# The first head group's scores: four bursts of 32-row products in place of a stacked operand

## The edit

All 16 units of the first group are scored directly from `kq_parts`, so its stack is no longer made, and the first transfers into a stack are those of group 1. The units of this group are taken by row tile: four successive units are the four heads with the same 128 query rows, where before two query blocks of one head followed each other. A burst scores four units: hi x hi of the four heads, then the second product of each, then the third. It writes four banks, the three score banks and `o_bank`, and waits until the four units before it have all been read. The first burst stands where units 0 to 2 were scored; the others come two steps before their first unit is turned. `o_bank` no longer holds the q projection of group 1 at the start, which goes to `chunk_bank0`; the first V chunk moves from step 0 to step 1. ScalarE does two exponentials ahead of the high part of that q, and VectorE three maxima ahead of its low part, the first of them ahead of the low part of k.

```diff
+BLOCK_PARTS = [(K_HI, Q_HI), (K_LO, Q_HI), (K_HI, Q_LO)]
-DIRECT = 4
+DIRECT = UNITS_G
+BURST_AHEAD = 2
 CHUNKS = [
-    ((0, 0, 0), 'v', 0, 0, 1),
+    ((1, 1, 1), 'v', 0, 0, 1),
...
-    a, n2 = divmod(r, PER_HALF)
+    if u < DIRECT:
+        n2, a = divmod(r, A)
+    else:
+        a, n2 = divmod(r, PER_HALF)
...
-        first_bank = [chunk_bank[0], turn_bank[0], chunk_bank[1], turn_bank[1], o_bank]
+        first_bank = [chunk_bank[0], turn_bank[0], chunk_bank[1], turn_bank[1], chunk_bank[0]]
...
+        def bank_of(u):
+            if u < DIRECT:
+                return (score_bank + [o_bank])[u % A]
+            return score_bank[u % SCORE_BANKS]
...
-            stack(0, 0)
-            load_rest()
             stack(0, 1)
+            load_w(7)
+            load_bias(bo_rows, bo, bo_loaded)
+            for t in range(G):
+                load_x(1, t)
             load_resid(0)
...
+            def direct(u, n):
+                b, g, half, a, n2, t = unit(u)
+                own, (k_part, q_part) = slice(HD * a, HD * a + HD), BLOCK_PARTS[n]
+                return pe.matmul(bank_of(u)[:, :], kq_parts[own, 0, q_part, t * P:(t + 1) * P], kq_parts[own, 0, k_part, :],
+                                 start=(n == 0), stop=(n == len(BLOCK_PARTS) - 1), tile_position=(HD * a, 0))
+
+            def burst(first):
+                pe.wait_ge(kq_lo_ready, 2)
+                wait(pe, max_done, first)
+                for n in range(len(BLOCK_PARTS)):
+                    for u in range(first, first + A):
+                        last = direct(u, n)
+                        if n == len(BLOCK_PARTS) - 1:
+                            last.then_inc(scores_done, 1)
...
-            for u in range(SCORES_AHEAD):
-                scores(u)
+            burst(0)
...
             for s in range(TOTAL):
-                if s + SCORES_AHEAD < TOTAL:
+                if s + BURST_AHEAD < DIRECT and (s + BURST_AHEAD) % A == 0:
+                    burst(s + BURST_AHEAD)
+                if DIRECT <= s + SCORES_AHEAD < TOTAL:
                     scores(s + SCORES_AHEAD)
...
# ScalarE
-            exponential(0)
+            for u in range(AHEAD):
+                exponential(u)
             chunk("q", 1, 0, first_bank[4])
-            for u in range(1, AHEAD):
-                exponential(u)
...
# VectorE
             w_low_part(3)
+            row_max(0)
             for (kind, index), bank in zip(FIRST_CHUNKS[2:4], first_bank[2:4]):
                 chunk(kind, index, 0, bank)
-            row_max(0)
+            for u in range(1, AHEAD + 1):
+                row_max(u)
             for (kind, index), bank in zip(FIRST_CHUNKS[4:], first_bank[4:]):
                 chunk(kind, index, 0, bank)
-            for u in range(1, AHEAD):
-                row_max(u)
 
             for s in range(TOTAL):
-                if s + AHEAD < TOTAL:
+                if AHEAD < s + AHEAD < TOTAL:
                     row_max(s + AHEAD)
```

More of the change, by code:

```diff
@@ L138, in unit, with column @@
     half, r = divmod(r, UNITS_H)
-    a, n2 = divmod(r, PER_HALF)
+    if u < DIRECT:
+        n2, a = divmod(r, A)
+    else:
+        a, n2 = divmod(r, PER_HALF)
     return b, g, half, a, n2, half * PER_HALF + n2
+def column(u):
+    b, g, half, a, n2, t = unit(u)
+    return b * UNITS + g * UNITS_G + half * UNITS_H + a * PER_HALF + n2
 def vector_takes(u):
@@ L167, in before_in_bank @@
             return kind, index, b
-    return ("k", bank, 0)
+    return ("k", 1, 0) if bank else ("q", 1, 0)
 def wait(engine, semaphore, count):
@@ L281, in sum_cols, with stack_count @@
             return slice(halves[0] * HN, (halves[-1] + 1) * HN)
+        def stack_count(b, g):
+            return 16 * BLOCKS * (b + 1 if g else b)
+        def bank_of(u):
+            if u < DIRECT:
+                return (score_bank + [o_bank])[u % A]
+            return score_bank[u % SCORE_BANKS]
         def heads(ap):
@@ L331, in stack @@
                 n = G * b + g
-                wait(sp, scores_done, UNITS_G * (n + 1 - STACK_SLOTS))
+                if n > STACK_SLOTS:
+                    sp.wait_ge(scores_done, UNITS_G * (n + 1 - STACK_SLOTS))
                 sp.wait_ge(kq_lo_ready, 2 * n + 2)
-                order = (2, 3, 0, 1) if (b, g) == (0, 0) else range(A)
-                for a in order:
+                for a in range(A):
                     own = slice(HD * a, HD * a + HD)
@@ L341, in stack @@
                                      kq_parts[own, n % KQ_SLOTS, parts].bitcast(F32)).then_inc(stack_loaded[g][a], 16)
-                    if between and a == order[1]:
+                    if between and a == 1:
                         between()
@@ L598, in scores @@
                 wait(pe, max_done, u + 1 - SCORE_BANKS)
[L599 to L610, removed]
+                rows = slice(t * P, (t + 1) * P)
+                pe.wait_ge(stack_loaded[g][a], stack_count(b, g))
+                slot = (G * b + g) % STACK_SLOTS
+                pe.matmul(bank_of(u)[:, :], q_stack[:, slot, a, rows], k_stack[:, slot, a, :], start=True, stop=True).then_inc(scores_done, 1)
             def turn_p(u):
@@ L634, in weigh_v @@
                     if i == 0:
-                        bank_free(("q", 1, 0))
+                        pe.wait_ge(max_done, DIRECT)
                 for a in range(A):
@@ L738, in exponential @@
                 act.wait_ge(max_done, u + 1)
-                nc.scalar.activation(p_rows[:, u % SLOTS, :], p_rows[:, u % SLOTS, :], ACT.Exp, bias=neg_max[:, u:u + 1],
-                                     scale=-1.0, accum_out=row_sum[:, u:u + 1]).then_inc(exp_done, 1)
+                nc.scalar.activation(p_rows[:, u % SLOTS, :], p_rows[:, u % SLOTS, :], ACT.Exp, bias=neg_max[:, column(u):column(u) + 1],
+                                     scale=-1.0, accum_out=row_sum[:, column(u):column(u) + 1]).then_inc(exp_done, 1)
             def chunk(kind, index, b, bank):
@@ L748, in chunk @@
                         before, g = divmod(n - KQ_SLOTS, G)
-                        for a in range(A):
-                            act.wait_ge(stack_loaded[g][a], 16 * BLOCKS * (before + 1))
-                        act.wait_ge(scores_done, DIRECT)
+                        if n == KQ_SLOTS:
+                            act.wait_ge(scores_done, DIRECT)
+                        else:
+                            for a in range(A):
+                                act.wait_ge(stack_loaded[g][a], stack_count(before, g))
                         act.wait_ge(lin_done, n + 1 - KQ_SLOTS)
@@ L831, in row_max @@
                 dve.wait_ge(scores_done, u + 1)
-                nc.vector.tensor_tensor_reduce(p_rows[:, u % SLOTS, :], score_bank[u % SCORE_BANKS][:, :], adj_rows[:, t, :], -1.0, BIG,
-                                               ALU.add, ALU.min, neg_max[:, u:u + 1]).then_inc(max_done, 1)
+                nc.vector.tensor_tensor_reduce(p_rows[:, u % SLOTS, :], bank_of(u)[:, :], adj_rows[:, t, :], -1.0, BIG,
+                                               ALU.add, ALU.min, neg_max[:, column(u):column(u) + 1]).then_inc(max_done, 1)
             def w_low_part(i):
```

## The program it belongs to

```python
# x (16, 512, 384), adj (16, 512, 512), 12 heads of 32
q = (x @ Wq.T).reshape(B, N, 12, 32)
k = (x @ Wk.T).reshape(B, N, 12, 32)
v = (x @ Wv.T + bv).reshape(B, N, 12, 32)
a = einsum('bnhd,bmhd->bhnm', q, k) * 384 ** -0.5 + adj[:, None]
pad_mask = all(a == 0, axis=-1)
a = softmax(where(pad_mask[..., None], -inf, a), axis=-1)   # nan_to_num
o = einsum('bhnm,bmhd->bnhd', a, v).reshape(B, N, 384)
return layernorm(x + o @ Wo.T + bo)
```

## Baseline

| | before |
|---|---|
| time, median of 3 | 164.81 us (164.36 to 165.16) |
| profiled execution, its span | 164.3 us |
| TensorE busy | 154.2 us (94%) |
| VectorE busy | 127.9 us (78%) |
| ScalarE busy | 121.8 us (74%) |
| chain that ended last: PE, DMA | 85%, 8% |
| transfers into `kq_stack` | 72 of 128.0 KB, 3.1 us each to landing |
| `score_bank` products of 96 rows | 92, 440 ns each |

### Its profile

One profiled execution on the slowest core, in us unless ns is written; L12 is line 12 of the kernel. 1 busy time (PEld: TensorE's weight loads), 2 busy tenths in 40 slices (PEclk: granted clock), 3 DMA queues, 4 the chain that ended last, 5 costly groups with the idle time before them and its releaser, 6 DMA issues.

```text
span 164.3 us, 3454 instructions; the slowest of 8 cores (160.3 to 164.3 us)
## 1 busy us (share of the span) xinstructions
PE 154.2 (94%) x1023; PEld 115.7 (70%) x1023; DVE 127.9 (78%) x329; ACT 121.8 (74%) x293; POOL 51.5 (31%) x92
## 2 busy tenths in 40 slices
PE   7699959999999999999999999999999999999960
PEld 2277749988846888747886759984778855868760
DVE  0457464989898999736978938998979997898793
ACT  3457448789866999986999968987979976897200
POOL 2004202200999285100052000951002881173112
PEclk9999996999999999999999999999999999999995
DMA  4897999991169502658509730004940111001022
GB/s 162 189 279 204 225 269 225 253 221 57 16 218 212 133 4 51 141 150 190 178 6 249 173 91 0 0 4 91 205 93 0 48 47 55 0 2 48 4 96 96
DMA packets 10674, 19.23 MB, mean 117 GB/s; under 512 B 1696, under 2 KB 4768, under 8 KB 10656
## 3 DMA queue, kind: packets, MB, share of 16 engines
q1 hardware_dynamic: 10656, 19.01, 45.9%
HBM read 8.00 MB, written 1.57 MB: 58 GB/s over the span
## 4 chain that ended last, share of the span: by engine, by line
PE 85%; DMA 8%; SPq 2%; ACT 2%; DVE 1%; issue 1%; POOLq 0%; POOL 0%; ACTq 0%
PE turn_bank L621 27%; PE chunk_bank L513 22%; PE score_bank L610 14%; PE o_bank L641 14%; DMA kq_stack<-kq_parts 4%; DMA x_cols<-x_t 3%; PE score_bank L513 3%; PE chunk_bank L592 2%; PE chunk_bank L567 1%; PE chunk_bank L544 1%; SPq L340 1%; PE turn_bank L544 1%; SPq L302 1%; POOLq L179 0%; DVE kq_parts L854 0%
## 5 line engine op out<-in xcount | busy, mean ns | idle before, releaser
L739 ACT ACTIVATE p_rows<-p_rows,neg_max 128x512 f32<-128x512 f32 x96 | 68.7, 717 | 11.0 <-DVE neg_max L832 10.6
L832 DVE CUSTOM_DVE_ANT_0 p_rows<-score_bank,adj_rows 128x512 f32<-128x512 f32 x96 | 64.1, 683 | 3.5 <-PE score_bank L610 3.4
L621 PEld LDWEIGHTS turn_bank<-ident,p_rows 128*128 128x128 f32 x384 | 46.0, 142 | 19.9 <-ACT p_rows L739 9.5
L621 PE MATMUL turn_bank<-ident,p_rows 128*128 128x128 f32 x384 | 59.3, 277 | 0.0
L610 PE MATMUL score_bank<-kq_stack 96*128 96x512 f32 x92 | 40.4, 440 | 1.8 <-DMA kq_stack<-kq_parts 1.8
L787 ACT ACTIVATE pt<-turn_bank 128x512 f32<-128x512 f32 x52 | 30.7, 591 | 11.6 <-PE turn_bank L621 10.6
L971 DVE COPY pt<-turn_bank 128x512 f32<-128x512 f32 x44 | 30.2, 687 | 7.6 <-PE turn_bank L621 7.1
L641 PE MATMUL o_bank<-pt,v_rows 128*32 128x512 f32 (+1 forms) x224 | 23.5, 537 | 0.0
L610 PEld LDWEIGHTS score_bank<-kq_stack 96*128 96x128 f32 x92 | 17.7, 192 | 3.0 <-issue 2.1
L739 ACT ACTIVATION_READ_ACCUMULATOR p_rows<-p_rows,neg_max 128x1 f32 x96 | 18.2, 190 | 0.0
L456 POOL TENSOR_TENSOR ot_lo<-o_cols,ot_hi 128x512 fp32r<-128x512 f32 x3 | 3.9, 1292 | 31.6 <-ACT ot_hi L778 31.6
(11 more groups left out here) (111 smaller groups left out, 210.4 us busy)
## 6 DMA issues: line engine op xcount, KB each, us to landing
kq_stack<-kq_parts SPq DMA_DIRECT2D x72, 128.0 KB, 3.1
adj_rows<-adj SPq DMA_DIRECT2D x8, 256.0 KB, 5.4
x_cols<-x_t SPq DMA_DIRECT2D x6, 256.0 KB, 7.8
resid<-x SPq DMA_DIRECT2D x2, 768.0 KB, 5.1
out<-resid SPq DMA_DIRECT2D x8, 192.0 KB, 1.9
pt<-w SPq DMA_DIRECT2D x6, 192.0 KB, 6.8
pt<-w SPq DMA_DIRECT2D x1, 576.0 KB, 8.8
resid<-w SPq DMA_DIRECT2D x1, 576.0 KB, 6.6
```

Source lines behind the costliest of these rows:

```text
L621: last = pe.transpose(turn_bank[u % TURN_BANKS][:, m * P:(m + 1) * P], p_rows[:, u % SLOTS, m * P:(m + 1) * P], ident[:, :])
L739: nc.scalar.activation(p_rows[:, u % SLOTS, :], p_rows[:, u % SLOTS, :], ACT.Exp, bias=neg_max[:, u:u + 1], scale=-1.0, accum_out=row_sum[ ...
L832: nc.vector.tensor_tensor_reduce(p_rows[:, u % SLOTS, :], score_bank[u % SCORE_BANKS][:, :], adj_rows[:, t, :], -1.0, BIG, ALU.add, ALU.mi ...
```

## Timing with the edit

New time over old: 0.994, so faster.

The changed kernel takes 163.87 us (median of 19 runs, 163.44 to 166.01), against 164.81 us for the kernel before, 19 runs too. The ratio is 0.994, with a 95% interval of 0.991 to 0.997. It is faster by 0.6%, about 1 us, where 3.7 us were forecast. 163.87 us also lies outside the range of 159.6 to 162.9.

What follows compares the result with a forecast made beforehand. TensorE was taken as the bound, stalled early by the first stack: 4.3 us saved by the fifth unit, less 0.6 us for lost lead, leaves 3.7 us off 164.81 us, so 161.1 us, range 159.6 to 162.9.

Steps and rivals of the forecast that it cites:

- The stall of 1.80 us as the kernel's state: Before unit 4, TensorE stands still 1.80 us for the first stack; without it the fifth unit comes 4.3 us earlier.
- The clock of 0.57 as the lower level "for about half that stretch": From 24 to 28 us the granted clock of 0.57 was read as the lower level for about half that stretch.
- the sum: Start of the kernel: fifth unit turned at 23.5 instead of 27.78 us, 4.3 us earlier; less 0.6 us, 3.7 us remain.
- That late stacks matter at all: At unit 4: the first stack's transfers take 7.27 us and TensorE waits for them; the change takes this stack away.
- The bursts at 0.8 to 1.1 us: First group's scores: twelve products alternating over four row tiles take 0.8 to 1.1 us, the price of four stacked products.
- the rival that row tiles don't overlap: First group: 48 products cost 11.0 us instead of about 5.5, kernel ends at 166 us; slower by over 0.5% got 0.05.
- "TensorE's work stays about the same": First group: three products a unit in place of one leave TensorE's total work about unchanged.
- 0.6 us given back through the lost lead: First group: each burst needs its four banks empty, so VectorE and ScalarE get less lead; 0.6 us taken off.
- The adjacency sum behind the third burst: In 32 to 36 us, with VectorE and ScalarE nearly always busy, this sum stands right behind that burst; within the 0.6 us.
- "Behind the first group TensorE sets the pace, so the rest reaches the end": After the first group: TensorE sets the pace, so the remaining 3.7 us reaches the kernel's end.

## Review

### Why the prediction was right in its direction and wrong in its size

The main cause of the outcome: the change gains because the slowest core no longer waits for late transfers into the stacks, not because the work of a core got shorter. Three numbers bear it out. Counted from its first score product, an undisturbed core ends at 146.8 to 147.0 us before and at 147.3 to 147.5 us after: 0.5 us later. With the kernel before left as it was except for the order of some loads, so that both of the first stacks land in time, the time fell to 163.38 us, a ratio of 0.995 (0.993 to 0.998); the change itself brought 0.994 (0.991 to 0.997). And with the old transfers put back into the changed kernel, the gain was gone: 164.24 us, ratio 1.002 (0.998 to 1.006). What is left open is which waits the executions without a profile had: the waits themselves were seen in one execution of the kernel before and one with its loads partly moved.

- **The stall of 1.80 us as the kernel's state: this is the step that failed.** The forecast took a wait for the first stack, and the clock of 0.57 after it, from the profile's core, and counted 4.3 us from turning the fifth unit at 23.5 us instead of 27.78 us. The 23.5 us were right: on core 7 that is 9.5 us after the first score, and all eight cores of the changed kernel turn the unit then. The 27.78 us were not the kernel's. That was core 7. Counted from the first score it turned that unit at 13.7 us, six of the seven others at 10.3 to 10.4 us and core 2 at 10.8 us; on core 5 TensorE was busy throughout from 20 to 28 us, at a clock of 1.00. What the change saves up to the fifth unit on such a core is 10.3 - 9.5 = 0.8 us. The other 3.4 us (13.7 - 10.3) were one core's misfortune in one execution: with a span of 164.3 us and the 1.9 us that a time has over the longest span, I estimate about 166.2 us for that execution, above the 164.36 to 165.16 us of the three times of before. The forecast took the saving off their median, 164.81 us. The list of cores could have told it beforehand: the others had spans of 160.3 to 162.6 us. Waits for the first stack do recur, of 0.23 us on core 2 in the same execution and of 0.36 to 1.02 us on three cores in the run with only the second batch's x moved, but none so long, and on no other core in a profile here does the clock fall before the last 5 us of its span.

- **The clock of 0.57 as the lower level "for about half that stretch": misread, though no term of the sum rests on it.** At full speed for a part of 4 us and at half speed for the rest, a mean of 0.57 needs 3.4 us at the lower level. Core 7 of the kernel before, microsecond by microsecond, gives the same (0.32, 0.50, 0.50 and 0.38 below full speed are half of 3.4 us):

```profile
23.00:24.00 1.00, 1.00 (x8) 0.86 (x8) 0.53 (x1) 0.23 (x1) 0.00 (x0) 1.00 1.05 283
24.00:25.00 1.00, 1.00 (x7) 1.00 (x6) 0.85 (x4) 1.00 (x4) 0.00 (x0) 0.68 1.03 244
25.00:26.00 1.00, 1.00 (x5) 0.80 (x5) 0.00 (x0) 1.00 (x3) 0.00 (x0) 0.50 1.10 267
26.00:27.00 1.00, 1.00 (x5) 1.00 (x4) 0.37 (x1) 1.00 (x4) 0.26 (x1) 0.50 0.94 201
27.00:28.00 1.00, 1.00 (x5) 0.80 (x5) 0.93 (x3) 0.40 (x3) 0.74 (x1) 0.62 1.04 191
```

- **That late stacks matter at all: right, but for another stack too, and through the slowest of eight.** Cores 4 and 6 waited 0.72 and 1.39 us for the stack of group 1, which the forecast did not name. It stood behind the first stack and the second batch's x in the same queue. With these loads alone moved behind it the kernel took 163.95 us, ratio 0.997 (0.995 to 1.000), and 4 of 96 core spans were above 162.2 us instead of 25 of 160. The profiled execution of the changed kernel with the old transfers put back (164.24 us) shows no wait, so which transfer was late there, and whether one was, stays open.

- **The bursts at 0.8 to 1.1 us, and the rival that row tiles don't overlap: the forecast was right.** A burst takes 0.90 us. The page TensorEngine Tiling (Array Packing) of the Trainium skill, section Key Properties, says that different tiles can load weights and multiply in parallel, and that a change of the tiling mode drains the engine. This trace agrees with the first, twelve products in 0.90 us. For the second it has a hint at most: the first full matmul behind a burst starts 0.32 us after the last product of 32 rows, where products of 128 rows follow each other at 0.23 us. But distances of 0.31 to 0.32 us stand behind a unit's transposes too, where the tiling does not change.

- **"TensorE's work stays about the same": wrong, it fell.** On core 5, from the first score to unit 16, I added up for each kind of matmul the distance from its start to the next start. Scores, direct and stacked, took 6.7 us before and take 4.75 us now. The 16 stacked products of before took 4.2 us, 0.26 us each, so four cost 1.05 us where a burst costs 0.90 us. Most of the saving comes from the first units: the twelve direct products of before, nine of them in two row tiles and three in one, took 2.5 us.

- **0.6 us given back through the lost lead: right in kind, far too small.** From the fifth unit on it was 1.3 us: there the changed kernel is 0.8 us ahead of an undisturbed core of before, at unit 16, the first of the next group, it is 0.5 us behind. With it the sum is 0.8 - 1.3 us, a loss of 0.5 us on such a core, where the forecast had a gain of 4.3 - 0.6. In the same sum of distances the transposes went from 5.8 to 7.4 us, the V products from 7.1 to 7.6, k and q with the linear sums from 6.45 to 6.8. These 2.5 us took the 1.9 us of shorter scores and 0.6 more. Three waits of TensorE are named in the trace, 0.42 us for ScalarE's exponential and 0.22 and 0.48 us for VectorE; that the rest of the 2.5 us is waiting for these two engines too is likely, but not shown. A burst waits until four banks have been read, and the next four maxima can start only behind it. The adjacency sum behind the third burst was named in the forecast as the danger, and it is: with the sum moved from step 6 to step 9 unit 9 comes 0.6 us earlier and the end 0.5 us earlier, 146.8 to 147.0 us, level with the kernel before. The page TensorEngine Tiling (Array Packing) of the Trainium skill, section PSUM Bottleneck, warns that tiling speeds up the products but not the reading of their banks. This case agrees: 1.9 us less for the scores, 2.5 us more for everything between them.

- **"Behind the first group TensorE sets the pace, so the rest reaches the end": right.** From unit 16 to the end an undisturbed core takes about 120.8 us before and after.

### What to carry to other kernels

Before a wait of the slowest core is taken for the kernel's, look for it on the other cores, from a common event such as the first product: as a first estimate, what only one core shows is worth the difference between the slowest and the median span over many executions, here 162.5 - 161.4 = 1.1 us instead of 4.3. Where several cores run the same program and the time is that of the slowest, a transfer that lands just in time on the median core can be a cost, and the order of the loads in the queue is a cheap thing to try. It has to be looked at on all cores again: one order tried here only exchanged the late stacks for a late weight and a late adjacency tile, and the ratio was 1.000. When products get cheaper by running in bursts, count how long the engines that empty the banks stand idle before each burst, and keep other long work of theirs out of the steps behind it.

### What the runs showed of the hardware that was not expected

- Products of row tiles 1 to 3 started beside the first product of tile 0 though two more of tile 0 stood ahead of them in the program. In the run with the bursts unit by unit the four first starts lie within 0.03 us, while the second product of tile 0 started 0.33 us after its first, and a burst took 0.92 us, against 0.90 us in the interleaved order. It is not always so: in the kernel before, where each unit waits for a semaphore of its own, nothing of the second and third unit started before 0.57 us after the first product (14.01 and 14.59 us on core 5). That the waits make the difference was not tested.
- The same transfers land at very different times on the eight cores. The first stack's heads 2 and 3, issued from 13 to 15 us on, had head 2 landed 4.2 us (core 6) to 8.6 us (core 7) after the first score, in one execution of the kernel before.
- The granted clock fell to the lower of 1.2 and 2.4 GHz for about 3.4 us on the one core that had stood still for 1.80 us. It was still 1.00 in the microsecond after TensorE had gone back to work at 22.82 us, and fell between 24 and 25 us. It cost 1.4 us beside the 2.0 us lost at the wait itself (unit 1 of core 7 is 2.0 us behind its neighbours, unit 4 is 3.4 us). Core 6, which waited 1.39 us, kept a mean clock of 0.994 over its span, and core 1 in the run with the second batch's x moved kept 0.997 with a wait of 1.0 us.
